# Two arrangements of y and ten contiguous slots per tile in an interaction network on eight cores

**Profile.** The page is one execution under the profiler, slowest core; times in us unless marked ns, Lnnn a source line. Parts: engine busy times, 40 slices in busy tenths (PEclk is TensorE's granted clock), DMA queues, the critical chain, the costliest instruction groups (busy, mean ns, idle before and its releaser), DMA issues.

```text
span 236.9 us, 1918 instructions; the slowest of 8 cores (231.6 to 236.9 us)
## 1 busy us (share of the span) xinstructions
PE 217.8 (92%) x627; PEld 106.9 (45%) x633; DVE 160.9 (68%) x181; ACT 45.5 (19%) x85; POOL 92.4 (39%) x84
## 2 busy tenths in 40 slices
PE   0197999999899999999959999999999999999996
PEld 0035777745444444443424344434443663434444
DVE  3068557885958963879279999396869874199212
ACT  2024104206102510124104101311121210310011
POOL 3756566564664777368738882000000000000000
PEclk9999799999999999999999999999999999999999
DMA  4735396279977999994899599999958960000000
GB/s 82 217 78 159 45 227 191 71 126 248 283 253 192 255 341 270 266 352 128 187 295 363 125 258 288 361 171 296 354 181 245 364 210 0 0 0 3 0 0 0
DMA packets 27528, 44.33 MB, mean 187 GB/s; under 512 B 4004, under 2 KB 8729, under 8 KB 27518
## 3 DMA queue, kind: packets, MB, share of 16 engines
q1 hardware_dynamic: 22470, 40.18, 56.2%
q0 software_dynamic: 2560, 0.66, 4.8%
q10 hardware_dynamic: 2488, 3.37, 4.1%
HBM read 41.20 MB, written 3.00 MB: 187 GB/s over the span
## 4 chain that ended last, share of the span: by engine, by line
PE 79%; DMA 12%; DVE 4%; issue 2%; ACT 1%; ACTq 1%; DVEq 0%
PE ps L431 68%; DMA rots<-copies 4%; DMA rows<-tables,idx 4%; DMA selb<-sel_bent 4%; PE ps L417 3%; DVE z L719 2%; PE ps L485 2%; DMA copies<-rots 1%; PE ps L408 1%; PE ps L469 1%; PE ps L453 1%; PE ps L502 1%; ACTq L653 1%; PE ps L462 0%; ACT rots L584 0%
## 5 line engine op out<-in xcount | busy, mean ns | idle before, releaser
L431 PE MATMUL ps<-z,w1s 128*128 128x512 f32 (+3 forms) x360 | 146.4, 554 | 0.0
L379 POOL DMA_INDIRECT rows<-tables,idx x80 | 92.2, 1153 | 51.2 <-DVE z L719 29.1
L719 DVE TENSOR_TENSOR z<-rots,y 128x1024 f32<-128x1024 f32 (+1 forms) x80 | 87.9, 1149 | 22.7 <-ACT y L600 15.8
L431 PEld LDWEIGHTS ps<-z,w1s 128*128 128x128 f32 (+1 forms) x360 | 67.2, 193 | 71.2 <-issue 64.5
L431 PE MATMUL ps<-z,w0s 117*128 117x512 f32 (+1 forms) x126 | 51.6, 547 | 2.4 <-DVE z L719 2.4
L431 PEld LDWEIGHTS ps<-z,w0s 117*128 117x128 f32 x126 | 23.0, 190 | 25.2 <-issue 22.2
L719 DVE TENSOR_TENSOR z<-rots 117x1024 f32<-117x1024 f32 (+1 forms) x20 | 20.9, 1084 | 12.7 <-DMA rots<-copies 7.1
L600 ACT ACTIVATE y<-ps,bias 64x512 f32<-64x512 f32 (+1 forms) x18 | 11.4, 634 | 55.2 <-PE ps L431 54.8
L719 DVE TENSOR_TENSOR z<-ps,rots 117x512 f32<-117x512 f32 (+2 forms) x16 | 13.5, 856 | 8.5 <-PE ps L417 7.7
L485 PE MATMUL ps<-top1b 128*128 128x512 bf16 x13 | 5.4, 580 | 11.2 <-DMA selb<-sel_bent 11.2
L584 ACT ACTIVATE rots<-ps 128x1024 f32<-128x1024 f32 (+2 forms) x9 | 8.2, 906 | 31.7 <-PE ps L408 28.6
(11 more groups left out here) (52 smaller groups left out, 50.0 us busy)
## 6 DMA issues: line engine op xcount, KB each, us to landing
rots<-copies SPq DMA_DIRECT2D x42, 768.0 KB, 13.4
rots<-copies SPq DMA_DIRECT2D x6, 384.0 KB, 9.4
copies<-rots ACTq DMA_DIRECT2D x7, 234.0 KB
rows<-tables,idx POOLq DMA_INDIRECT x80, 6.3
copies<-rots ACTq DMA_DIRECT2D x7, 156.0 KB
w1s<-w_all SPq DMA_DIRECT2D x1, 896.0 KB, 5.7
rots<-copies SPq DMA_DIRECT2D x7, 128.0 KB, 15.1
top<-wt SPq DMA_DIRECT2D x1, 512.0 KB
```

The costliest lines, as they stand in the source:

```text
L379: pool.indirect_dma_start(rows[:, t, j * D:(j + 1) * D], None, tables, bass.IndirectOffsetOnAxis(ap=idx[:, at:at + 1], axis=0))\
L431: last = nc.tensor.matmul(acc(layer, t)[:, 0:cols(t)], weights, z[0:r, n % NZ, c, 0:cols(t)], start=first_step and c == 0, stop=final and ...
L719: nc.vector.tensor_tensor(z[0:r, n % NZ, 0:w, 0:c], operand, factor.unsqueeze(1).to_broadcast([r, w, c]), ALU.mult).then_inc(z_made, 1)
```

**Timings so far.**

| | before |
|---|---|
| the profiled execution | 238.74 us |
| its span, slowest core (core 4) | 236.9 us |
| spans of the eight cores | 232.2, 236.6, 232.4, 235.4, 236.9, 231.6, 232.8, 231.9 us |
| PE busy | 217.8 us (92%) |
| DVE busy | 160.9 us (68%) |
| ACT busy | 45.5 us (19%) |
| POOL busy | 92.4 us (39%) |
| queue of the slot loads (and others of SyncE) | 40.18 MB, 56.2% of 16 engines' span |
| longest waits of PE after its first matmul | 2.4 us (for z, near 121 us), 1.7 us (for ep of tile 1), 1.3 us (for ep of tile 3, near 60 us) |
| granted TensorE clock, mean | 0.993 on five cores, 1.000 on three |

**Reference program.**

```python
e = stack([tbl_f[ids[:, f]] for f in range(39)], axis=1)      # (2048, 39, 16)
def cin(h, h0, W, b):                                          # per row of the batch and per d of 16
    z = einsum('bhd,bmd->bhmd', h, h0).reshape(B, -1, D)
    return relu(einsum('oc,bcd->bod', W, z) + b[None, :, None])
y0 = cin(e, e, W0, b0)                                         # W0 (128, 39*39)
y1 = cin(y0[:, :64], e, W1, b1)                                # W1 (128, 64*39)
z = sum(concatenate([y0[:, 64:], y1], axis=1), axis=-1)        # (2048, 192)
h = relu(concatenate([z, dense_ctx], 1) @ W_top1 + b_top1)     # 208 -> 512
h = relu(h @ W_top2 + b_top2)                                  # 512 -> 256
y = h @ W_top3                                                 # 256 -> 1
```

**Change tried.** Layer 1 needs every pair of a row of y (64) and a feature (39). Before, 128 partitions held y twice, and 20 slots gave the 39 features. Now y stands in two arrangements, the second with the quarters of 32 partitions swapped, and ten slots serve both: each step is a pair of slots (`j`) and an arrangement (`v`). A slot's row is `p % 32 + 10 * (p // 32) + slot`, so that a run of slots is one contiguous piece of DRAM per partition; 78 rows are copied instead of 195. ScalarE writes the second arrangement in four operations of 32 partitions. For tiles 4 to 8 the gathered f32 rows are transposed by VectorE in one operation and copied to DRAM from there; the three parts, the base product and the ScalarE copy go, and the bent arrangement is loaded by four DMAs. The number of products per tile does not change.

```diff
-C0, C1 = 7, 20
-COPIES = 5
+DIRECT = 4
+QUARTER, SLOTS = 32, 10
+C0, C1 = 7, 2 * SLOTS
+COPY_ROWS, REPEATS = 2 * F, 2
+STEPS1 = [(0, 0), (1, 0), (0, 1), (1, 1), (2, 0), (2, 1), (3, 0), (3, 1), (4, 0), (4, 1)]
-RUNS = [(1, 4), (4, 7), (7, 10), (10, 13), (13, 16), (16, 19), (19, 20)]
+RUNS = [(1, 4), (4, 7), (7, 10)]
 PREPARE = {1: ((0, -1), (0, -1), (0, 1)), 2: ((1, 1), (1, 2), (1, 4)), 3: ((2, 0), (2, 1), (2, 2)),
-           4: ((2, 10), (2, 11), (2, 12)), 5: ((3, 8), (3, 9), (3, 11)), 6: ((4, 5), (4, 6), (4, 8))}
-PREPARE.update({k: ((k - 2, 3), (k - 2, 4), (k - 2, 6)) for k in range(7, NT)})
+           4: ((2, 10), None, None), 5: ((3, 9), None, None), 6: ((4, 6), None, None)}
+PREPARE.update({k: ((k - 2, 4), None, None) for k in range(7, NT)})
+def replicates(t, layer, i):
+    return in_psum(t, layer, i) and not (layer and STEPS1[i][1])
...
             def rotations(t):
                 for j, (lo, hi) in enumerate(RUNS):
-                    if not by_dma(t, j):
-                        continue
                     if t >= 3:
-                        sp.wait_ge(z_made, number[(t - 2, 1, (hi - 1) // 2)] + 1)
-                    r = H1 if lo == HALF_SLOT else 128
-                    src = bass.AP(tensor=copies.tensor, offset=t * COPIES * F * COLS + first_copy_row(lo) * cols(t),
-                                  ap=[[cols(t), r], [6 * cols(t), hi - lo], [1, cols(t)]])
-                    sp.dma_start(rot(t, lo, hi)[0:r], src).then_inc(rots_in(t, j)[0], 16)
+                        sp.wait_ge(z_made, number[(t - 2, 1, steps_with(hi - 1)[-1])] + 1)
+                    if t >= DIRECT and j == 0:
+                        for p, n, q in BENT_PIECES:
+                            src = bass.AP(tensor=copies.tensor, offset=(t * COPY_ROWS + bent(p)) * cols(t),
+                                          ap=[[(SLOTS - C0) * cols(t), q], [cols(t), n], [1, cols(t)]])
+                            sp.dma_start(bent_of(t)[p:p + q * n, :], src).then_inc(rots_in(t, j)[0], 16)
+                        lo = 0
+                    w = (hi - lo) * cols(t)
+                    src = bass.AP(tensor=copies.tensor, offset=t * COPY_ROWS * COLS + lo * cols(t),
+                                  ap=[[SLOTS * cols(t), 128 // QUARTER], [cols(t), QUARTER], [1, w]])
+                    sp.dma_start(rot(t, lo, hi), src).then_inc(rots_in(t, j)[0], 16)
...
+            def copy_turned(t):
+                act.wait_ge(ep_made, t + 1)
+                for g in range(GROUPS):
+                    lo, hi = PER_GROUP * g, min(PER_GROUP * (g + 1), F)
+                    src = turned[32 * g:32 * g + hi - lo, :].unsqueeze(1).to_broadcast([hi - lo, REPEATS, COLS])
+                    to = bass.AP(tensor=copies.tensor, offset=(t * COPY_ROWS + lo) * COLS,
+                                 ap=[[COLS, hi - lo], [F * COLS, REPEATS], [1, COLS]])
+                    act.dma_start(to, src).then_inc(copied[t % 2], 16)
             def layer0_out(t):
...
                 for half in (slice(0, H1), slice(H1, 128)):
-                    nc.scalar.activation(y2[half, t % 2, 0:w], acc(0, t)[0:H1, 0:w], ACT.Relu, bias=bias0[0:H1, :])\
+                    nc.scalar.activation(y2[half, t % 2, 0, 0:w], acc(0, t)[0:H1, 0:w], ACT.Relu, bias=bias0[0:H1, :])\
                         .then_inc(y0_out, 1)
+                for q in range(4):
+                    to, by = slice(q * QUARTER, (q + 1) * QUARTER), slice((1 - q % 2) * QUARTER, (2 - q % 2) * QUARTER)
+                    nc.scalar.activation(y2[to, t % 2, 1, 0:w], acc(0, t)[by, 0:w], ACT.Relu, bias=bias0[by, :])\
+                        .then_inc(y0_swapped, 1)
...
             for t in range(2, NT):
-                if t + 2 < NT:
+                if t + 2 < DIRECT:
                     prepare(t + 2)
...
-                if 4 <= t < NT - 2:
-                    base_out(t + 2)
-                    copy_features(t + 2)
+                if DIRECT <= t + 2 < NT:
+                    copy_turned(t + 2)
                 if t + 1 < NT:
                     layer0_out(t + 1)
-                if t < 4:
+                if t + 2 < DIRECT:
                     base_out(t + 2)
                     copy_features(t + 2)
...
+                if layer and STEPS1[i] == (0, 1):
+
+                    dve.wait_ge(y0_swapped, 4 * (t + 1))
...
+            def turn(t):
+                dve.wait_ge(gathered[t], 16 * GATHERS[t])
+                if t > DIRECT:
+
+                    dve.wait_ge(copied[(t - 1) % 2], copies_out(t - 1))
+                dve.wait_ge(widened, 2)
+                nc.vector.transpose(turned[:, :], wide_rows[:, t % 2, :].rearrange("p (j d) -> p d j", d=D))\
+                    .then_inc(ep_made, 1)
```

More of the change, by code:

```diff
@@ L18 @@
 GATHER_AT = [sum(GATHERS[:t]) for t in range(NT + 1)]
-STRIDE = 11
-THIRDS = 3
-K0 = THIRDS * F
-C0, C1 = 7, 20
-COPIES = 5
-ROTATIONS = [0] + list(range(18, 0, -3)) + list(range(16, 0, -3)) + list(range(17, 0, -3)) + [C1 - 1]
-HALF_SLOT = C1 - 1
-assert sorted(ROTATIONS) == list(range(C1)) and set(ROTATIONS[:C0]) == set(range(0, 3 * C0, 3))
+DIRECT = 4
+QUARTER, SLOTS = 32, 10
+C0, C1 = 7, 2 * SLOTS
+COPY_ROWS, REPEATS = 2 * F, 2
 S0, S1 = (C0 + 1) // 2, C1 // 2
-RUNS = [(1, 4), (4, 7), (7, 10), (10, 13), (13, 16), (16, 19), (19, 20)]
+STEPS1 = [(0, 0), (1, 0), (0, 1), (1, 1), (2, 0), (2, 1), (3, 0), (3, 1), (4, 0), (4, 1)]
+assert sorted(STEPS1) == [(j, v) for j in range(SLOTS // 2) for v in range(2)]
+RUNS = [(1, 4), (4, 7), (7, 10)]
 ORDER = [(1, i) for i in range(6)] + [(0, i) for i in range(S0)] + [(1, i) for i in range(6, S1)]
@@ L65, in part_row, with window, feature, row_of_y @@
     return 32 * (f // PER_GROUP) + n * PER_GROUP + f % PER_GROUP
[L68 to L78, removed]
-def bent(p):
-    return (p - STRIDE * (THIRDS - 1 - p // F)) % F
+def window(p):
+    return p % QUARTER + SLOTS * (p // QUARTER)
+def feature(p, slot):
+    return (window(p) + slot) % F
+def row_of_y(p, v):
+    return (p + QUARTER * v) % H1
+def bent(p):
+    q = p // QUARTER
+    back = C0 * q if q < 3 else 0 if window(p) < F else C0 if window(p) < F + C0 + 3 else 2 * C0
+    return (window(p) - back) % F
+BENT_PIECES = [(0, QUARTER, 3), (96, 9, 1), (105, 10, 1), (115, 13, 1)]
+assert all(bent(p + q * n + k) == (bent(p) + (SLOTS - C0) * q + k) % F
+           for p, n, m in BENT_PIECES for q in range(m) for k in range(n))
 def chunks(layer, i):
     return [c for c in (2 * i, 2 * i + 1) if c < (C1 if layer else C0)]
+def slots_of(layer, i):
+    j = STEPS1[i][0] if layer else i
+    return [s for s in (2 * j, 2 * j + 1) if s < (SLOTS if layer else C0)]
+def steps_with(slot):
+    return [i for i in range(S1) if slot in slots_of(1, i)]
 def runs_of(layer, i):
-    return [j for j, (lo, hi) in enumerate(RUNS) if any(lo <= s < hi for s in chunks(layer, i))]
+    return [j for j, (lo, hi) in enumerate(RUNS) if any(lo <= s < hi for s in slots_of(layer, i))]
 def steps_of(t):
@@ L112, in in_psum @@
     return t == 0 or (t in (1, 2, 3) and layer == 0)
-def by_dma(t, j):
-    return t > 0 and not all(in_psum(t, 1, s // 2) for s in range(*RUNS[j]))
+def replicates(t, layer, i):
+    return in_psum(t, layer, i) and not (layer and STEPS1[i][1])
 def prepared_in(t, p, what):
@@ L131, in psum_users @@
         for p, (layer, i) in enumerate(steps_of(t)):
-            if in_psum(t + 1 - layer, layer, i):
+            if replicates(t + 1 - layer, layer, i):
                 users.append(("step", n))
@@ L146, in dlrm_cin_program @@
     number = {step: n for n, step in enumerate(order)}
-    psum_rank = {n: k for k, n in enumerate(n for n, step in enumerate(order) if in_psum(*step))}
+    psum_rank = {n: k for k, n in enumerate(n for n, step in enumerate(order) if replicates(*step))}
     users = psum_users()
@@ L160, in dlrm_cin_program @@
         selb0 = sb("selb0", [128, 2, 128], bf16)
-        sels = sb("sels", [128, C1, 128], bf16)
+        sels = sb("sels", [128, SLOTS, 128], bf16)
         w0s = sb("w0s", [128, C0, L0], f32)
@@ L186, in dlrm_cin_program @@
         idx = sb("idx", [128, GATHER_AT[NT]], i32)
-        rows = sb("rows", [128, NT, PER_GROUP * D], f32)
+        rows = sb("rows", [128, DIRECT, PER_GROUP * D], f32)
+        wide_rows = sb("wide_rows", [128, 2, 32 * D], f32)
+        turned = sb("turned", [128, COLS], f32)
         rest1 = sb("rest1", [128, D, PER_GROUP], f32)
@@ L193, in dlrm_cin_program @@
         ep = sb("ep", [128, NEP, COLS], bf16)
-        rots = [sb(f"rots{k}", [128, 1 + C1, COLS], f32) for k in range(2)]
-        y2 = sb("y2", [128, 2, COLS], f32)
+        rots = [sb(f"rots{k}", [128, (1 + SLOTS) * COLS], f32) for k in range(2)]
+        y2 = sb("y2", [128, 2, 2, COLS], f32)
         z = sb("z", [128, NZ, 2, COLS], f32)
@@ L257, in dlrm_cin_program @@
         ep_made = sem("ep_made")
+        widened = sem("widened")
         base_done = sem("base_done")
@@ L265, in dlrm_cin_program @@
         y0_out = sem("y0_out")
+        y0_swapped = sem("y0_swapped")
         y1_out = sem("y1_out")
```

(116 more changed lines are left out.)

2 lines of the change are left out of this document (1 added, 1 removed).

**Outcome.** The kernel now needs 20.6% more time.

The changed kernel takes 288.03 us (median of 10 runs, 286.21 to 292.09) against 238.67 us of the kernel before (237.29 to 240.51); the ratio is 1.2055, 95% interval 1.2014 to 1.2095. The forecast was 234.8 us. In some executions of every kernel here the cores of one die run slower at a lower clock; the ratios leave those out, and so do the medians given for the two kernels with cut loads, where they were five of ten and one of four.

The account below looks back on a forecast made before the run. TensorE was taken to bound the kernel: 239.8 - 1.1 - 2.2 - 2.4 + 0.9 = 235.0 us, put at 234.8 for shorter late loads. Range: 231.5 to 238.8 us, 8 times in 10; slower by over 1% had 0.08.

Parts of the forecast that it names:

- that the loads carry half the bytes and are therefore shorter: Slot loads of the later stages: half the bytes, late loads shorter everywhere; the sum of 235.0 us was lowered to 234.8.
- That TensorE bounds the kernel and only the work beside its products can change: Whole kernel: TensorE busy 217.8 of 236.9 us, from 60 us on stopping only when data are late.
- That the products keep their cost, put at nothing: TensorE's products, 27 slots of z per tile: number and cost both stay, so no term in the sum.
- Five base products less, 2.2 us: TensorE, tiles 4 to 8: no base product needed; a pair takes 0.43 us, five pairs save 2.2 us.
- Half of tile 0's replications less, 1.1 us: TensorE, layer 1 of tile 0: ten slots replicated instead of twenty; five matmul pairs of 0.22 us save 1.1 us.
- The stop of 2.4 us near 121 us: TensorE's one long later stop, waiting on tile 5's copies and load: goes, as copies leave some 7 us earlier; saves 2.4 us.
- The four more reads on ScalarE, 0.9 us lost: ScalarE, four more accumulator reads per tile, about 0.68 us each: most hide, but tile 3's rounding starts later, losing about 0.9 us.
- The way to the other side that was named: Swapped y late or ScalarE held in copies: TensorE stops about 1 us in eight stages, about 243 us; no separate chance given.

**Why the prediction was wrong.**

**The main cause.** The new slot load names its source as 4 groups of 32 rows, and such a load runs on 4 of the 16 DMA engines: its queue had exactly 4 packets under way in 75% of the time, where 16 was the commonest number before. At the 102 GB/s that 4 engines moved, a tile's 2.88 million bytes (slots and bent arrangement) take 28 us, and with the weights of the top layers, loaded once, a stage took 31.7 us. TensorE needs 23.2 us for it. So the loads set the time. With the source walked as 128 rows, and the same bytes, number of loads, piece lengths, waits and arithmetic, the kernel took 234.7 us instead of 288.0, with 16 packets at once; with 8 groups 263.9 us, with 2 groups 451.9. With the same data loaded as four loads of 32 partitions it took 234.5 us. The page DMA: Bandwidth & Descriptors of the Trainium skill, section Why a DMA increments its semaphore by 16 and not by 1, gives the rule that the slowest dimension bounds the number of engines; the 2, 4, 8 and 16 packets under way with 2, 4 and 8 groups and 128 rows agree with it.

**The step that failed: that the loads carry half the bytes and are therefore shorter.** The bytes did fall, from 4.85 to 2.62 million for a tile's slots (in the whole queue from 40.18 to 23.79 MB), but a tile's loads took 28 us where they had taken about 20, since 4 engines moved them and not 16. The forecast had no term for the shape of the load. The diff held it in plain sight: the first entry of the source went from `[cols(t), r]` with r = 128 to `[SLOTS * cols(t), 128 // QUARTER]`.

**That TensorE bounds the kernel and only the work beside its products can change.** It held for the kernel before (217.8 us busy of 236.9) but not for the one after, where TensorE waited 43.5 us for z while VectorE waited 79.1 us for slots. It holds again with 128 rows in the source: from 85 to 226 us TensorE is busy for all 141 us.

**That the products keep their cost, put at nothing.** Their number stayed, their cost did not. Before, a slot held two features (times 64 rows of y), so the last of the 39 made a product of 64 partitions in each tile; with ten slots and two arrangements all have 128. The last 56 matmul records of layer 1, two tiles' worth of such ends, took 24.72 us before (204.71 to 229.43) and take 24.04 us with the loads cut into quarters (201.22 to 225.26), without a wait in either: 0.34 us a tile, 2.4 us for the seven tiles of full width. In the kernel before, four records around the short product begin 0.53 us apart, the others 0.43. Why is not shown.

**Five base products less, 2.2 us.** Right as far as the runs show. With the loads cut into quarters, TensorE begins the last run of the top layers at 225.3 us, where the kernel before began at 229.4; 4.2 us are gained, all after 76.8 us. The five pairs are 2.2 of them, the short products about the rest.

**Half of tile 0's replications less, 1.1 us.** The matmuls went; the gain did not arrive on the core that sets the time. With the loads cut into quarters TensorE stops there for 2.1 us at 31.2 us, and its first layer-0 products of tile 2 start at 47.09 us, where they started at 47.11 on the slowest core before. VectorE stands idle for 3.9 us ahead of that stop and the profile names no releaser; the reason is open. Cores 0 to 3 all have such a stop, cores 4 to 7 have none: there these products start at 41.8 to 42.4 us instead of 44.8 to 47.1, and the spans end at 224.1 to 224.8 us, against 227.5 to 232.8 on cores 0 to 3.

**The stop of 2.4 us near 121 us.** The copies do leave earlier (ScalarE issues tile 5's at 99.4 us instead of 108.1), but with the loads cut into quarters the slowest core had stops of 1.3, 0.8 and 0.2 us instead, 2.3 in all. They went with 128 rows in the source, and with the bent arrangement's load cut too. The full 2.4 us could not be had in any case: only core 4 stopped so long; core 1 stopped for 0.9 us and its span was only 0.3 us shorter (236.6 us).

**The four more reads on ScalarE, 0.9 us lost.** The mechanism was right, the size too large. Tile 3's rounding was forecast to begin at 58.3 us and began at 58.45, but TensorE was back at its products at 60.69 us instead of 60.60, a loss of 0.1 us. Its stop grew from 1.3 to 1.6 us as it came to it earlier.

**The way to the other side that was named**, swapped y or copies on ScalarE too late, 243 us, was not what happened: both are in the kernels of 234.7 and 234.5 us. The kernel came out slower by a path that the prediction did not list.

**That the kernel with cut loads meets the forecast, 234.5 us against 234.8, is in part luck.** The sum started at 239.8 us, the median of three runs, where ten gave 238.7; of its savings 1.1 us and nearly all of 2.4 us did not arrive on the slowest core, of its 0.9 us lost only 0.1 did, and the 2.4 us of the short products, which it did not have, came in their place.

**The clock came along.** With TensorE waiting for slots, its granted clock from 85 to 226 us averaged 0.87, between its levels of 1.2 and 2.4 GHz; it was 1.00 in the same stretch when the loads were fast. TensorE's busy time rose to 226.9 us from the 212.4 us of the kernel with cut loads. This follows the starved loads and is not a second cause: it went when they were mended.

**What to carry to other kernels.**

When a diff rewrites the pattern of a load, read the first number of the source before counting bytes: a small outermost number can cost more than half the bytes save. (The destination's first number was 128, or 32 for the cut loads; no run varied it alone.) A DMA share that stays near a fixed fraction of 16 engines, 2 to 4 tenths here, with a flat rate while others wait for that queue, says that the transfers use few engines; the number of packets under way at once tells how many. Make the rows of all partitions the outermost dimension, or cut the transfer. And a metric of the slowest core takes a gain only as far as that core, and the next slowest, have it.

**What the runs showed that was not expected.**

- The outermost number moved the rate of the slot loads: 52 GB/s with 2 groups, about 104 with 4, bursts of 340 with 128 rows.
- With 8 groups it did not scale: 8 packets at once, but 16.3 GB/s an engine by the queue's line, 263.9 us.
- A busy share can mislead between shapes. The loads cut into quarters have the queue at 47.8%, the same bytes in three loads of 128 rows at 31.9%, and the two kernels took 234.5 and 234.7 us. A 6 KB packet took 0.44 us in the first and 0.25 us in the second.
- A product of 64 partitions among products of 128 cost TensorE 0.34 us a tile, by the 24.72 and 24.04 us above.
- VectorE's transpose of 128x512 f32 took 1.03 us, that of 128x512 bf16 0.70 us, less than twice as long for twice the bytes.
